# Softmax sums in spare columns of the value products, division with queries on partitions, and a new order table

## The edit

- The products with `ZP` and `ZL` are gone. The columns 16 and 17 of each 32 columns of `VP` and column 17 of `VR` now hold the masks, so that the value product gives the two sums of a pair of heads beside its values. Both groups of heads (g = 0, 1) now use the columns 0 to 15 and each has a bank of its own, held only for its two rounds.
- Each bank is copied to SBUF by ScalarE (`attn_out`), transposed by PE (`attn_T`), so that queries lie on partitions; VectorE takes the reciprocals of the sums alone (`attn_inv`), and multiplies (`attn_mul`); PE transposes back (`attn_back`), ScalarE copies to SBUF.
- In the set-up chains on VectorE (`setup_rhs`) and GpSimd (`setup_film`), independent steps move between dependent ones, and waits stand only ahead of what needs them.
- `ORDER` is a new table.

```diff
+            if g == 1 and n == 1:
+                out.append(("attn_out", b, 0))
+            if g == 1 and n == 2:
+                out += [("attn_T", b, 0), ("attn_inv", b, 0), ("attn_mul", b, 0)]
         out.append(("pv", b, 2 * g))
-    out += [("pv", b, 3), ("attn_sum", b, 0), ("attn_sum", b, 1), ("o_proj", b, 0), ("ln_stats", b, "moe"), ("ln_aggr", b, "moe"),
+    out += [("pv", b, 3), ("attn_out", b, 1), ("attn_T", b, 1), ("attn_inv", b, 1), ("attn_mul", b, 1), ("attn_back", b, 0), ("o_proj", b, 0), ("ln_stats", b, "moe"), ("ln_aggr", b, "moe"),
...
 ORDER = """
-H S H M H S K5 W2 F2 H3 F3 K H2 K2 M K H5 K4 H K2 W6 H5 K4 H3 K2 H4 K2 H2 K7 H2 K H3 K W2 K W4 H2 K2 E2 K H3 E2 K H2 E
...
+S H2 M H W S K H2 K H K F H F W2 H2 M F3 K2 W K H2 K4 H2 K2 H K5 H W H2 W H2 K2 H5 K4 H3 W H7 W K3 H3 K4 H W H3 W4 H W
+E2 H E2 H2 E6 H E4 H3 E K5 E3 K H C2 K E4 C E3 H E2 K E3 H3 C K2 E4 K H2 E2 H K C E4 C E K2 E3 H2 E2 C E H E3 H E2 C
...
-                    for n, vr in enumerate((ZL, VR)):
-                        dst = side[FILL[("pv", b, 0, n)][0]]
-                        for q in range(NM):
-                            c = slice(32 * q, 32 * q + 32)
-                            if rest:
-                                mm = pe.matmul(dst[c, :], vr[c, b, g, :] if n else vr[c, g, :], PT[c, NM, :], start=False, stop=(g == 1), tile_position=(32 * q, 32 * q))
-                            else:
-                                mm = pe.matmul(dst[c, :], VP[:, b, g, q, :] if n else ZP[:, g, :], PT[:, q, :], start=(g == 0), stop=False,
-                                               tile_position=(0, 32 * q))
...
+                    for q in range(NM):
+                        c = slice(32 * q, 32 * q + 32)
+                        if rest:
+                            mm = pe.matmul(dst[c, :], VR[c, b, g, :], PT[c, NM, :], start=False, stop=True, tile_position=(32 * q, 32 * q))
+                        else:
+                            mm = pe.matmul(dst[c, :], VP[:, b, g, q, :], PT[:, q, :], start=True, stop=False, tile_position=(0, 32 * q))
...
+                if kind == "attn_T":
+                    dst, full = free_for(pe, kind, b, i)
+                    emptied(pe, "pv", b, 2 * i)
+                    for t in range(T):
+                        mm = pe.transpose(dst[:, t * P:(t + 1) * P], VZ[i][:, t * P:(t + 1) * P], ident)
+                    mm.then_inc(full, 1)
+                if kind == "attn_back":
+                    dst, full = free_for(pe, kind, b, i)
+                    for g in range(2):
+                        emptied(pe, "attn_T", b, g)
+                    for t in range(T):
+                        mm = pe.transpose(dst[:, t * P:(t + 1) * P], ON[:, t, :], ident)
+                    mm.then_inc(full, 1)
...
+                if kind == "attn_out":
+                    src, read = filled(act, "pv", b, 2 * i)
+                    act.activation(VZ[i][:], src[:], ACT.Copy).then_inc(read, 1)
+                if kind == "attn_back":
+                    src, read = filled(act, kind, b, i)
+                    act.activation(OT[:], src[:], ACT.Copy).then_inc(read, 1)
...
-                if kind == "attn_sum":
-                    src, read = filled(dve, "pv", b, 0, i)
-                    if i == 0:
-                        dve.reciprocal(OT[:], src[:]).then_inc(read, 1)
-                    else:
-                        emptied(dve, "pv", b, 0, 0)
-                        dve.tensor_tensor(OT[:], OT[:], src[:], ALU.mult).then_inc(read, 1)
+                if kind == "attn_inv":
+                    src, _ = filled(dve, "attn_T", b, i)
+                    dve.reciprocal(RZ0[:, i], src[:].rearrange("p (c o) -> p c o", o=32)[:, :, 16:18]).then_inc(z_inv, 1)
+                if kind == "attn_mul":
+                    src, read = filled(dve, "attn_T", b, i)
+                    dve.wait_ge(z_inv, 2 * b + i + 1)
+                    dve.tensor_tensor(ON.rearrange("p t (q g u d) -> p (t q) g u d", q=NM, g=2, u=2)[:, :, i],
+                                      src[:].rearrange("p (c o) -> p c o", o=32)[:, :, 0:16].rearrange("p c (u d) -> p c u d", u=2),
+                                      RZ0[:, i].unsqueeze(3).broadcast_to((P, T * NM, 2, HD0)), ALU.mult).then_inc(read, 1)
...
-                    gelem("f1", pool.tensor_scalar(WFs[:, 2 * D:4 * D], gc("wfo"), gate, None, ALU.mult))
-                    gelem("f2", pool.tensor_scalar(WFs[:, 0:2 * D], gc("wfi"), gate, None, ALU.mult))
-                    gelem("f3", pool.tensor_tensor(ga["ea"][:], WFs[:, 0:D], r2c("bi"), ALU.mult))
...
+                    made("f2", pool.tensor_scalar(WFs[:, 0:2 * D], gc("wfi"), gate, None, ALU.mult))
+                    pool.wait_ge(g_pool, GP["f2"])
+                    made("f3", pool.tensor_tensor(ga["ea"][:], WFs[:, 0:D], r2c("bi"), ALU.mult))
+                    made("f1", pool.tensor_scalar(WFs[:, 2 * D:4 * D], gc("wfo"), gate, None, ALU.mult))
```

More of the change, by code:

```diff
@@ L232 @@
-W4 Z O3 W O3 Z4 O Z2 O Z O3 Z O3 Z3 W3 O2 Z2 O Z W O3 W Z6 W O Z O Z
+S H2 M H W S K H2 K H K F H F W2 H2 M F3 K2 W K H2 K4 H2 K2 H K5 H W H2 W H2 K2 H5 K4 H3 W H7 W K3 H3 K4 H W H3 W4 H W
+E2 H E2 H2 E6 H E4 H3 E K5 E3 K H C2 K E4 C E3 H E2 K E3 H3 C K2 E4 K H2 E2 H K C E4 C E K2 E3 H2 E2 C E H E3 H E2 C
+U2 E H U E5 C H E2 U E2 U E3 H C H3 T E2 H T2 H2 T2 E H2 T2 H E2 H E H4 T H C T H3 E3 T2 H2 E3 H2 E C T U T H3 E T E11
+C H2 C E3 H2 E C E H2 E2 H E H2 E C U2 E H4 E3 U E8 T E T H T U E2 C H2 C U E3 H E2 C E U T5 E4 T2 C E5 H2 E2 C H E3 H
@@ new lines @@
+E2 H E3 T4 C H E2 T E C T E3 T2 H2 E H2 E2 C T4 E T H3 E H3 E H E T E H4 T E C H4 T H E3 H E H2 E2 U3 C H3 U E4 U H E2
+C T2 O2 E6 H T C E5 H4 O E4 C H U E H2 T O E2 T O T3 E2 O2 T C H2 E4 C O T2 E4 T H C U2 O U E2 T E6 T U T2 E4 U O T H2
+T2 E2 T C H T H C O H2 T4 E6 T O2 E5 C E C O U H E5 T3 E H C E7 O T H T E5 T E C2 H O E3 T4 H E2 O2 T E4 T O C E2 C E2
+H2 O2 E O T H2 E O T U3 H2 E3 C O2 U H4 O E U2 E3 H E H5 T2 H T H2 T O2 E H C E O H2 T3 E4 C E T E3 H O2 E T H E6 H C
+E H E2 O H E4 H C E3 C T C U E U T2 O U E2 T H U E3 H5 T5 U O T2 H O T E3 T4 E T3 E T H C T E4 C E3 O E3 C O2 T2 E2 U
@@ L233 @@
+T3 E9 C E6 C E3 T E O E3 O2 E C T E3 C T2 E2 O5 T E2 C O E4 U2 O2 E U E U C E2 O E U E T2 C T E3 O E3 C T E6 C E T E5
+T U E2 O4 T3 C T E4 C E2 O E3 T E C O E2 C U2 T O U2 T3 U T5 O T5 O T2 O T2 O T3 U T6 W3 T Z5 T O Z W5 Z W Z O Z2 O5
+Z2 W2 O2 W Z4 O Z O Z O3 Z3 O2 Z3 O3 Z O Z O Z2 O W Z2 O Z O Z W
 """
@@ L279, in needed @@
         return [former, ("ln_apply", b, "attn")]
-    if kind == "attn_sum":
-        return [("pv", b, ROUNDS - 1)] if i == 0 else [former]
+    if kind == "attn_out":
+        return [former, ("pv", b, 2 * i + 1)]
     if kind == "smax_T":
@@ L395 @@
 FILLS = {"setup_k": 2, "setup_v": 5, "setup_film": 1, "setup_rhs": 2, "norm_T": 1, "q_proj": 1, "smax": 3, "smax_T": 1,
-         "score": 1, "o_proj": 1, "router": 1, "w_T": 1, "b2_add": 1, "text_q": 1, "topk": 1, "am_T": 1, "film": 1,
+         "score": 1, "attn_back": 1, "o_proj": 1, "router": 1, "w_T": 1, "b2_add": 1, "text_q": 1, "topk": 1, "am_T": 1, "film": 1,
          "dft": 2, "idft": 1, "ffn_up": HC, "ffn_down": 1, "quant_T": 1, "quant_mm": 1, "kgen_mm": 1, "kgen_dft": 2}
@@ L405, in round_of, with hold_fills @@
     return 2 * (i // NG) + (i % NG == NM)
+def hold_fills(kind, b, i):
+    if kind == "pv" and i % 2 == 0:
+        return [("H", ("pv", b, i, 0))]
+    if kind == "attn_out":
+        return [("R", ("pv", b, 2 * i, 0))]
+    if kind == "attn_T":
+        return [("H", (kind, b, i, 0))]
+    if kind == "attn_mul":
+        return [("R", ("attn_T", b, i, 0))]
+    return []
 def place_fills(order):
@@ L428, in place_fills @@
             take((kind, b, i, n))
[L429 to L433, removed]
+        for what, key in hold_fills(kind, b, i):
+            if what == "H":
+                held.add(take(key))
+            else:
+                held.discard(where[key][0])
     return where
@@ L439 @@
          "kgen_mul": ("t1", "t2"), "kgen_tab": ("tab", "t3"), "kgen_amp": ("t4",)}
-G_RHS = ["ra0", "ra1", "ra2", "rf", "rf2", "rs"]
+G_RHS = ["ra0", "ra1", "ra2", "rs", "rf", "rf2"]
 G_DVE = (["ar", "ai", "d1", "u", "d2", "uk", "a32", "r", "d3", "u32a", "dd", "u32k", "om", "u32", "cb1", "om2", "cb",
@@ L445 @@
          + [("ks", 0), ("ks", 1), "kd", "kd0", "spec"])
-G_POOL = (["f1", "f2", "f3", "f4", "b1", "b2", "b3", "b4", "b5", "b6", "m1", "m2"]
+G_POOL = (["f2", "f3", "f1", "f4", "b1", "b2", "b5", "b3", "b4", "b6", "m1", "m2"]
           + [(n, i) for i in range(ND) for n in ("m1", "m2")] + ["skip"])
@@ L565, in recurrent_layers @@
         PT = sb("PT", [P, NPT, S])
-        OT = qr
+        VZ = [qs, qr]
+        OT = qs
+        RZ0 = sb("RZ0", [P, 2, T * NM, 2])
+        ON = xn_head
         R14 = sb("R14", [P, T, 14])
@@ L684, in recurrent_layers @@
         m_hi, m_spread = sem("m_hi"), sem("m_spread")
-        pv_done, xb_ready = sem("pv_done"), sem("xb_ready")
```

(104 more changed lines are left out.)

13 lines of the change are left out of this document (removed).

## What the kernel has to compute

```python
q = (query @ Wq + bq).reshape(B, Nq, NUM_HEADS, HEAD_DIM).transpose(0, 2, 1, 3)
k = (key @ Wk + bk).reshape(B, Nk, NUM_HEADS, HEAD_DIM).transpose(0, 2, 1, 3)
v = (value @ Wv + bv).reshape(B, Nk, NUM_HEADS, HEAD_DIM).transpose(0, 2, 1, 3)
attn = jnp.einsum('bhqd,bhkd->bhqk', q, k) * SCALE
attn = jax.nn.softmax(attn, axis=-1)
out = jnp.einsum('bhqk,bhkd->bhqd', attn, v)
out = out.transpose(0, 2, 1, 3).reshape(B, Nq, QUERY_DIM)
return out @ Wo + bo
```

## The kernel as it stood

| | before |
|---|---|
| median of 3 runs | 528.72 us (529.0, 518.0, 528.72) |
| profiled execution, its own time | 516.68 us |
| its span | 514.9 us, mean granted clock 0.950 |
| PE, PEld busy | 461.6 us (90%), 366.4 us (71%) |
| DVE, ACT, POOL busy | 394.4 us (77%), 255.4 us (50%), 144.3 us (28%) |
| chain that ended last | PE 73%, DVE 19%, issue 3% |

### One profiled run, no edit

How to read it: one execution, slowest core, us unless ns; L and a number is a source line. 1 busy time by engine, 2 the same in 40 slices (tenths; PEclk the granted TensorE clock), 3 DMA queues, 4 the chain that set the end, 5 groups by cost and what they waited for, 6 DMA issues and landing times.

```text
span 514.9 us, 9296 instructions
## 1 busy us (share of the span) xinstructions
PE 461.6 (90%) x3049; PEld 366.4 (71%) x3057; DVE 394.4 (77%) x1665; ACT 255.4 (50%) x544; POOL 144.3 (28%) x277
## 2 busy tenths in 40 slices
PE   4717879999999999999999999999999999878773
PEld 3414448889669888669878888669798889456662
DVE  5899996546494877659975996987887597686767
ACT  4618776544554563745365466525835435621040
POOL 6930222200210421222024353013434403422121
PEclk9955989999999999999999999999999999977897
DMA  7410960040000040000004000000000000000000
GB/s 203 66 39 2 300 220 0 2 62 2 4 1 1 1 63 3 2 2 0 2 1 62 2 2 4 21 1 1 1 1 2 22 2 1 1 0 2 20 1 20
DMA packets 16180, 14.70 MB, mean 29 GB/s; under 512 B 1211, under 2 KB 14275, under 8 KB 16132
## 3 DMA queue, kind: packets, MB, share of 16 engines
q1 hardware_dynamic: 16132, 14.11, 12.1%
HBM read 8.79 MB, written 1.05 MB: 19 GB/s over the span
## 4 chain that ended last, share of the span: by engine, by line
PE 73%; DVE 19%; issue 3%; POOL 2%; ACT 2%; DMA 1%; POOLq 0%; DVEq 0%; ACTq 0%
PE moe_y L980 21%; PE moe_h L968 20%; PE side L1038 4%; PE side L1071 3%; PE side L1024 3%; PE side L1050 3%; PE side L925 2%; PE side L1059 2%; PE side L927 2%; PE side L1004 2%; PE side L824 2%; PE moe_h L990 1%; PE side L886 1%; DVE mx L1394 1%; PE side L937 1%
## 5 line engine op out<-in xcount | busy, mean ns | idle before, releaser
L1204 ACT ACTIVATE HT<-moe_h,W 128x256 f32<-128x256 f32 x256 | 115.1, 473 | 89.7 <-PE moe_h L968 89.0
L980 PEld LDWEIGHTS moe_y<-W,HT 128*128 128x128 f32 x1024 | 131.8, 191 | 9.1 <-issue 1.8
L968 PE MATMUL moe_h<-xnT_moe,W 128*128 128x256 f32 x512 | 136.1, 382 | 1.1 <-ACT xnT_moe L1146 0.8
L980 PE MATMUL moe_y<-W,HT 128*128 128x128 f32 x1024 | 135.2, 276 | 0.7 <-issue 0.3
L968 PEld LDWEIGHTS moe_h<-xnT_moe,W 128*128 128x128 f32 x512 | 87.1, 191 | 12.6 <-issue 5.6
L1456 DVE SCALAR_TENSOR_TENSOR X<-moe_y,RW,X 128x128 f32<-128x128 f32 x128 | 38.3, 341 | 14.2 <-PE moe_y L980 12.8
L1485 DVE MATCH_REPLACE8 area<-TOP,area 128x77 f32<-128x77 f32 x192 | 40.6, 223 | 0.0
L990 PE MATMUL moe_h<-W 128*128 128x256 f32 x112 | 32.4, 454 | 0.0
L1470 DVE MAX8 TOP<-area 128x8 f32<-128x77 f32 x192 | 31.2, 224 | 0.0
L990 PEld LDWEIGHTS moe_h<-W 128*128 128x128 f32 x112 | 26.2, 239 | 5.8 <-issue 1.0
L1394 DVE TENSOR_REDUCE mx<-side 128x6 f32<-128x462 f32 (+1 forms) x48 | 24.8, 577 | 6.9 <-PE side L886 6.9
(11 more groups left out here) (339 smaller groups left out, 816.5 us busy)
## 6 DMA issues: line engine op xcount, KB each, us to landing
W<-in_w SPq DMA_DIRECT2D x8, 512.0 KB, 8.3
QA<-Q SPq DMA_DIRECT2D x24, 128.0 KB, 4.1
X<-in_x SPq DMA_DIRECT2D x4, 256.0 KB, 7.3
KM<-area SPq DMA_DIRECT2D x6, 160.0 KB, 6.0
out_dram<-FO SPq DMA_DIRECT2D x3, 256.0 KB, 2.2
V<-in_vpack SPq DMA_DIRECT2D x1, 579.0 KB, 9.6
area<-in_gpack SPq DMA_DIRECT2D x1, 576.0 KB, 7.6
FW<-in_dftf SPq DMA_DIRECT2D x1, 512.0 KB, 7.2
```

The lines of the kernel that those rows point to most:

```text
L968: pe.matmul(moe_h[n % 2][:, 0:HS], W1[:, e, c * P:(c + 1) * P], xnT_moe[:, b % 2, h * HS:(h + 1) * HS], start=True, stop=True).then_inc(mo ...
L980: mm = pe.matmul(moe_y[m % 2][:, t * P:(t + 1) * P], HT[:, m % 2, c, t * P:(t + 1) * P], W2[:, e, c, :], start=(c == 0), stop=(c == HC - 1))
L1204: act.activation(HT[:, m % 2, c, :], moe_h[n % 2][:, 0:HS], ACT.Relu, bias=wc("b1")[:, e * HC + c:e * HC + c + 1]).then_inc(moe_h_ready, 1)
```

## Forecast, written ahead of the run

PE was taken to bound the kernel from about 85 to 450 us, VectorE before. 8.5 us from PE, about 1 us from the first row's division and half a us from set-up sum to 10 us: 510 us predicted, between 500 and 521.

## Timing with the edit

The kernel now needs 3.0% less time.

The changed kernel takes 502.62 us (median of 4 runs, 502.4 to 502.99); the kernel before ran beside it at 518.27 us, and in the later runs at medians of 518.1, 517.91 and 519.33 us. The ratio is 0.9701, with a 95% interval from 0.9678 to 0.9725: some 15.5 us less. Of the kernel before, some executions end near 529 us and are left out of the ratios; the others lie between 515.2 and 522.7 us.

The account below looks back on a forecast made before the run.

Parts of the forecast that it names:

- PE sets the time while the experts run, and the saved products count: From 85 to 450 us PE is full; products with ones go, transposes come: 2.85 us a row, 8.5 us over three rows.
- The first row gains 1 us by the division and half a us by the set-up chains: First batch row, VectorE on the path: new division chain gives back about 1 us, looser set-up waits perhaps half a us.
- The order of the new table was taken as zero, give or take 5 us: Set-up and tail: the new table's ordering can't be read from rows, so taken as zero, give or take 5 us.
- Some handing over: First batch row: hand-overs between engines in the new division chain, added without a size to its 2.7 us.
- three copies that fit on ScalarE: Each batch row: three new copies, 1.8 us, fit on ScalarE.
- The strongest way to the other side: New table delays first expert products or prolongs PE's low clock, about 12 us; copies delay moe_h likewise: 532 us.

## Review

### Why the prediction was right, and where it was short

The main cause, as the runs show it: the change is faster by 15.5 us because two things come together. The attention has fewer products for a PE that is full, and the new table puts other work between the new steps that wait for each other. Neither is enough alone. With the attention changed and the old table kept, the kernel took 539.8 us, with the new table and the old attention 522.4 us, against 518.1 us before. With the whole change, but the new attention steps moved side by side, it took 517.8 us: the distance between nine steps of each batch row is worth 15.2 us, as much as the whole gain. Below, the head is the time up to the first expert product (82.8 us before, 78.5 after), the expert stretch the time from there to the end of the last one (357.2 and 352.3 us), and the tail what is left (74.9 and 70.1 us).

The prediction forecast 510 us, between 500 and 521; the time is 502.6 us, inside, near the lower end. That is partly luck. The forecast was a sum: 8.5 us for the saved products, 1.5 us for the first batch row, nothing for the table. Two of these terms came out smaller, and the table, taken as nothing, gave some 5 us in the tail and decided whether the others hold. The kernel that had lost the whole gain, with 517.8 us, would have been inside the range too.

- **PE sets the time while the experts run, and the saved products count.** Right, but the term was too large: forecast were 8.5 us, and the expert stretch is 4.9 us shorter, with 5.8 us less work for PE. The forecast took the products at the busy time of their groups (4.2 us a row) and four transposes at their piece of the chain (0.45 us; in the changed kernel it is 0.44), two measures that do not go together, as groups overlap at their ends. With the value products run twice, 6.3 us of busy time in the stretch made it 5.0 us longer. By that share the 12.6 us of products with ones are an estimated 10 us, and nine sets of transposes at 0.44 us take 4 us back: 6 us, near the 5.8 measured. The other 0.9 us are idle time of PE, 2.2 instead of 1.3 us; a few matmul records are missing from these traces, so that so small a difference is not certain.
- **The first row gains 1 us by the division and half a us by the set-up chains.** The division gains half a us, if anything. VectorE's two operations fell from 3.98 to 0.81 us. But from the end of the value products to the end of the transposes back it is 3.1 us now, and ScalarE's last copy takes 0.57 us: some 3.7 us, where the forecast had 2.7 us and some handing over. Before, it was 4.2 us from VectorE's start to the output product (69.38 to 73.59 us). Behind the value products, which end at 68.26 us before and at 66.06 us after, the output product comes 5.3 us later both times: before, VectorE was busy elsewhere for the first 1.1 us, and now PE makes 2.13 us of products of the convolution kernel in between. With the old set-up chains the kernel took 503.1 us, so they are half a us at most.
- **What shortened the head by 4.3 us stood in no term.** 2.2 us of it lie ahead of the end of the first row's value products, and 1.9 us behind the output product, where 24 warm-up products (6.63 us) stood on the chain before and four (0.86 us) do after. The first part may not all be the change's: eight early products of PE took 2.05 us before and 1.14 us after, and 2.05 us again with the value products run twice, which put the first maxima that VectorE takes behind them 2.9 us later. VectorE has 58.9 instead of 73.3 us to do in the head, as the new table leaves a part of the convolution kernel's elementwise steps for later; but with the new table and the old attention it had 62.0 us there, and the head took 90.1 us, so that less work for VectorE is not enough.
- **The order of the new table was taken as zero, give or take 5 us.** This is the step that failed. In the tail the table gives 4.8 us: 74.9 to 75.8 us in three kernels with the old table, 70.1 us in every kernel with the new one, that with the old attention too. How much of it is the clock stays open. The same 16 products of one group took 448 ns each before and 382 ns after, as the groups at the end of this section show. In windows of 15 us from 440 us on PE's granted clock was on average 0.89, 0.77, 0.85, 0.92 and 0.76 before; after, in windows of 11 to 15 us from 430.8 us on, it was 1.00, 0.66, 1.00, 1.00 and 0.56. But with the attention changed and the old table kept, the granted clock of the tail was 0.86, as in the changed kernel, and the tail still took 75.3 us. And in the other two stages the table isn't an addition that can be left out of the sum: without it the attention's gain is a loss.
- **"Some handing over" and three copies that fit on ScalarE.** ScalarE had the room: 9.2 us more in a shorter expert stretch. But that the handing over has to be covered on PE, in the PE-full rows too, stood in no term of the sum. It costs 6.8 us more of idle time in the expert stretch when the steps stand together.
- **The strongest way to the other side** was a table that holds the first expert products back, at some 532 us. The new table didn't do that. But it is what the new attention does to the old table: the first expert product at 95.7 instead of 82.8 us, and 539.8 us.

The rule behind the main cause is seen in the trace first: with the steps side by side PE stood still in batch row 1 from 152.06 to 152.83 us for ScalarE's copy and from 153.47 to 154.53 us for VectorE's division, and the expert products that stood next in its list came after; with the steps apart, as in the change, it ran 1.75 us of expert products in the same place. By the Trainium skill, "TensorE: Matmul & The Clock Gate", in "Step-by-step: what each phase is for", matmuls stay in program order and only weight loads are pulled ahead; by "PSUM — Partial Sum Buffer", in "Engine vs sequencer instructions", the queues of ScalarE, VectorE and GpSimd are strictly first in, first out. The trace agrees, with 0.77 and 1.06 us of idle PE at these two places.

What stays open: which of the table's other moves make the head and the expert stretch fit, and whether a table made for the old attention would have gained as well. One to two expert steps between the new ones, put by hand into the old table, took 525.4 us, some 14 us less than side by side, and still more than before.

Two groups of PE behind the last expert product (line, operation, tiles, count, busy us, mean ns), of the kernel before:

```profile
L1050 PE MATMUL side<-area,FI 128*128 128x256 f32 x16 | 4.7, 448 | 2.5 <-DVE area L1551 2.5
L1038 PE MATMUL side<-area,FW 128*128 128x256 f32 x16 | 4.6, 449 | 0.0
```

and of the kernel after:

```profile
L1080 PE MATMUL side<-area,FI 128*128 128x256 f32 x16 | 3.7, 382 | 0.0
L1068 PE MATMUL side<-area,FW 128*128 128x256 f32 x16 | 3.6, 379 | 0.0
```

### What to carry to other kernels

Work that is saved on the full engine is a gain only if what takes its place does not make that engine wait: count the hand-overs of a new chain, and put other work of each engine between them, since each one works its list in order. Don't judge such a change in an old order: here it looked 4% slower with the old table and is 3% faster with one made for it. And a new order isn't a term of zero in a forecast; it is the condition under which the other terms hold.

### What was not expected of the hardware

A subtraction of VectorE with two inputs in SBUF (128x512, it writes the last piece of the queries) took 2393 ns before and 742 ns after. Before, it began at 29.37 us, 0.06 us after a product on GpSimd that ran from 29.31 to 31.22 us, and ended at 31.76 us; after, only short products of GpSimd ran beside it. So most of the 2.39 us is waiting for GpSimd, though the row shows VectorE as busy. By the Trainium skill, "SBUF — State Buffer", in "SBUF: two separate sides", an operation of VectorE with two SBUF inputs and one of GpSimd that reads SBUF lock each other out for the whole instruction, and the one that starts first goes first. The trace agrees: the subtraction ended 0.54 us after the product on GpSimd. A second operation of VectorE, begun 0.39 us into another GpSimd product, took 2.40 us where three others of its line took 0.66 to 0.69 us, and it ended 0.55 us after that product. It goes the other way too: after the change, a GpSimd product that began at 56.93 us beside three VectorE operations in a row took 3.00 us instead of 1.06 us, and ended 0.92 us after the last of them. So the busy time of VectorE in the head is no pure measure of its work, and what of the head's 4.3 us comes from that was not tried.
